# Four gathered tiles of each chunk fetched row by row from the queues of SyncE and ScalarE

### What is the reference?

```python
msg = jax.nn.relu(x[src] + edge_attr @ We + be)
aggr = jax.ops.segment_sum(msg, dst, num_segments=x.shape[0])
h = (1.0 + eps_gin) * x + aggr
h = jax.nn.relu(h @ W1 + b1) @ W2 + b2
h = jnp.where(h >= 0, h, NEG_SLOPE * h)
mu = jnp.mean(h, axis=-1, keepdims=True)
var = jnp.mean((h - mu) ** 2, axis=-1, keepdims=True)
h = (h - mu) / jnp.sqrt(var + LN_EPS) * gamma + beta
x = _layernorm(x + h, axis=-1)
```

### What does the change do?

In four of the five turns of a chunk (turns 0, 1, 2 and 4), one group's tile 6 is no longer gathered by GpSimd. ScalarE loads the tile's 128 node numbers into one partition of SBUF. SyncE (two tiles) and ScalarE (the other two) read them into registers, four at a time, and issue one DMA for each row of 64 floats. A tile's 128 rows are spread over 13 groups, 8 or 12 rows in each, after the engine's other work of the group. Before the group in which the tile is used, ScalarE copies it from `job_rows` into its place in `rows`, and VectorE waits for that copy. Tiles of chunk 0 stay with GpSimd: 50 tiles are moved in all. The buffer `past` now lies within `sq`.

```diff
+DIRECT_Q = {0: 3, 1: 2, 2: 4, 4: 1}
+DIRECT_TILE = TG - 2
+JOBS = sorted(DIRECT_Q)
+LISTED_AT = {4: 0, 2: 0, 1: 12, 0: 15}
+SP_JOBS = {4: 4, 1: 17}
+ACT_JOBS = {2: 1, 0: 17}
+JOB_GROUPS = 13
+AT_ONCE = 4
...
+        def has_direct(turn, q):
+            return turn.job is not None and q == DIRECT_Q[turn.job]
+
         def near_tiles(turn, q):
-            return TG - sum(of == q for of, _ in far_tiles(turn))
+            return TG - sum(of == q for of, _ in far_tiles(turn)) - has_direct(turn, q)
...
                 dve.wait_ge(far_row_ready, far_index(turn, q, TG - 1) + 2)
+            if has_direct(turn, q):
+                dve.wait_ge(job_placed[turn.job], turn.chunk + 1)
...
             nc.scalar.activation(msg[:, s, :], msg[:, s, :], ACT.Relu).then_inc(relu_done, 1)
+            after, q_after = at(turn, q, 1)
+            if has_direct(after, q_after):
+                act_place(act, after, q_after)
+
+        def act_place(act, turn, q):
+            j, at_job = turn.job, JOBS.index(turn.job)
+            act.wait_ge(job_loaded[j], 16 * P * turn.chunk)
+            act.wait_ge(rows_added, TURN * turn.n + q + 1)
+            nc.scalar.activation(rows[:, q % SLOTS, DIRECT_TILE * D:(DIRECT_TILE + 1) * D], job_rows[:, at_job, :],
+                                 ACT.Copy).then_inc(job_placed[j], 1)
...
+        def act_list(act, j, nth):
+            g = TURN * (TURNS_PER_CHUNK * nth + j) + DIRECT_Q[j]
+            act.wait_ge(job_placed[j], nth)
+            with nc.allow_non_contiguous_dma(reason="one node of each partition"):
+                act.dma_start(job_nodes[JOBS.index(j):JOBS.index(j) + 1, :],
+                              src[bass.ds(g, 1), :, DIRECT_TILE]).then_inc(nodes_loaded[j], 16)
+
+        def load_rows(eng, engine, j, nth, group):
+            batches, at_job = P // AT_ONCE, JOBS.index(j)
+            first, end = (k * batches // JOB_GROUPS * AT_ONCE for k in (group, group + 1))
+            if first == 0:
+                eng.wait_ge(nodes_loaded[j], 16 * nth)
+                eng.sem_inc(job_begun, 1)
+            _, nodes = nc.values_load_multi_w_load_instructions(
+                job_nodes[at_job:at_job + 1, first:end], engines=(engine,), min_val=0, max_val=N - 1,
+                skip_runtime_bounds_check_because="src holds the numbers of rows of x")
+            for p, node in zip(range(first, end), nodes):
+                eng.dma_start(job_rows[p:p + 1, at_job, :], x_be[bass.ds(node, 1), :]).then_inc(job_loaded[j], 16)
...
                     def far_turn(turn, chunk=None, i=0):
                         for q in range(TURN):
                             sp_index(sp, turn, q)
...
                                 sp_far(sp, *after, first_tile(*after))
+                            if chunk is not None:
+                                sp_jobs(sp, chunk, i * TURN + q)
...
+                        for i in range(2, TURNS_PER_CHUNK):
                             for q in range(TURN):
-                                act_messages(act, turn, q)
+                                act_messages(act, turns_of[i], q)
+                                act_jobs(act, c + 1, i * TURN + q)
```

More of the change, by code:

```diff
@@ L121 @@
     early_row: object = None
+    chunk: object = None
+    job: object = None
 def build(nc, x, xT, x_chunks, x_classes, src, dst, far_rows, far_cols, edges, consts, We, be, W1, b1, W2, b2,
@@ L166, in build @@
         far_keys = nc.dram_tensor("far_keys", (NFAR_ALL, P), I32, kind="Internal").ap()
+        job_nodes = sb("job_nodes", [len(JOBS), P], I32)
+        job_rows = sb("job_rows", [P, len(JOBS), D])
         x_be = nc.dram_tensor("x_be", (N, D), F32, kind="Internal").ap()
@@ L189, in build @@
         ln_eps = sb("ln_eps", [P, 1])
-        past = sb("past", [P, NG])
+        sq = sb("sq", [P, CW])
+        past = sq[:, 0:NG]
         counts = sb("counts", [P, 2])
@@ L197, in build @@
         y = sb("y", [P, CW])
-        sq = sb("sq", [P, CW])
         row_sum = sb("row_sum", [P, 2, BLOCKS])
@@ L217, in build @@
         class_added = sem("class_added")
+        nodes_loaded = {j: sem(f"nodes_loaded{j}") for j in JOBS}
+        job_begun = sem("job_begun")
+        job_loaded = {j: sem(f"job_loaded{j}") for j in JOBS}
+        job_placed = {j: sem(f"job_placed{j}") for j in JOBS}
         x_be_stored = [sem(f"x_be_stored{i}") for i in range(XB_BUFFERS)]
@@ L304, in chunk_turns @@
                     turn = replace(turn, doubles=(EARLY, LATE), early_row=NFAR + NLATE + chunk)
+                has_job = i in DIRECT_Q and not (isinstance(chunk, int) and chunk == 0)
+                turn = replace(turn, chunk=chunk, job=i if has_job else None)
                 got.append(turn)
@@ new lines, in nth_tile, with no_tile @@
+        def nth_tile(j, start, chunk):
+            return chunk + 1 if j * TURN + DIRECT_Q[j] < start else chunk
+        def no_tile(nth):
+            return isinstance(nth, int) and nth == 0
+        def act_list(act, j, nth):
[4 more added lines that the diff above has]
+                              src[bass.ds(g, 1), :, DIRECT_TILE]).then_inc(nodes_loaded[j], 16)
@@ new lines, in sp_jobs, with act_jobs @@
+        def sp_jobs(sp, chunk, at_group):
+            for j, start in SP_JOBS.items():
+                nth, group = nth_tile(j, start, chunk), at_group - start
+                if 0 <= group < JOB_GROUPS and not no_tile(nth):
+                    load_rows(sp, mybir.EngineType.SP, j, nth, group)
+        def act_jobs(act, chunk, at_group):
+            for j, listed in LISTED_AT.items():
+                nth = nth_tile(j, listed, chunk)
+                if at_group == listed and not no_tile(nth):
+                    act_list(act, j, nth)
+            for j, start in ACT_JOBS.items():
+                nth, group = nth_tile(j, start, chunk), at_group - start
+                if 0 <= group < JOB_GROUPS and not no_tile(nth):
+                    load_rows(act, mybir.EngineType.Activation, j, nth, group)
@@ L761, in _, with far_turn @@
                     sp_far(sp, first_chunk[FAR_TURN], 0, TG - 1)
-                    def far_turn(turn):
+                    def far_turn(turn, chunk=None, i=0):
                         for q in range(TURN):
@@ L772, in far_turn @@
                                 sp_far(sp, *after, first_tile(*after))
-                    for turn in first_chunk[FAR_TURN:]:
-                        far_turn(turn)
+                            if chunk is not None:
+                                sp_jobs(sp, chunk, i * TURN + q)
+                    for k in range(NCLASSES - XB_BUFFERS, NCLASSES):
+                        sp.wait_ge(x_be_stored[k % XB_BUFFERS], stored_by(k))
+                    for i in range(FAR_TURN, TURNS_PER_CHUNK):
+                        far_turn(first_chunk[i], 0, i)
                     with sp.Fori(0, NCHUNKS - 2) as c:
-                        for turn in whole_chunk(c):
-                            far_turn(turn)
+                        for i, turn in enumerate(whole_chunk(c)):
+                            far_turn(turn, c + 1, i)
                     for turn in left_turns():
@@ L842, in turns, with finishing_turns @@
                             act_messages(act, plain(n), q)
[L844 to L847, removed]
+                def finishing_turns(c, first, second, chunk=None):
+                    for q in range(TURN):
                         act_messages(act, first, q)
[L849 to L853, removed]
-                        act_messages(act, second, q)
[L855 to L860, removed]
+                        if q == 0:
+                            act_hidden(act, c)
+                        if q == 3:
+                            act_square(act, c, 0)
+                        if q == 4:
+                            act_root(act, c, 0)
+                        if chunk is not None:
+                            act_jobs(act, chunk, q)
+                    for q in range(TURN):
+                        act_messages(act, second, q)
+                        if q == 2:
+                            act_square(act, c, 1)
+                        if q == 3:
+                            act_root(act, c, 1)
+                        if q == 4:
+                            act_store(act, c)
+                        if chunk is not None:
+                            act_jobs(act, chunk, TURN + q)
                 def last_nodes(c):
@@ L878, in _ @@
                                 act_load_class(act, k + 2)
-                    turns(1, TURNS_PER_CHUNK)
+                    turns(1, FAR_TURN)
+                    for k in range(NCLASSES - XB_BUFFERS, NCLASSES):
+                        act.wait_ge(x_be_stored[k % XB_BUFFERS], stored_by(k))
+                    for i in range(FAR_TURN, TURNS_PER_CHUNK):
+                        for q in range(TURN):
+                            act_messages(act, first_chunk[i], q)
+                            act_jobs(act, 0, i * TURN + q)
```

(15 more changed lines are left out.)

### Where does the old version spend its time?

One profiled execution on the slowest core, in us unless ns is written; L12 is line 12 of the kernel. 1 busy time (PEld: TensorE's weight loads), 2 busy tenths in 40 slices (PEclk: granted clock), 3 DMA queues, 4 the chain that ended last, 5 costly groups with the idle time before them and its releaser, 6 DMA issues.

```text
span 3485.2 us, 65214 instructions
## 1 busy us (share of the span) xinstructions
PE 3308.0 (95%) x21664; PEld 2645.8 (76%) x21664; DVE 2222.4 (64%) x2907; ACT 346.7 (10%) x526; POOL 2613.1 (75%) x2759
## 2 busy tenths in 40 slices
PE   2699999999999999999999999999999999999996
PEld 1587778778777777787787777777787787787785
DVE  6566666666666666666666666667567567666665
ACT  2001001001001001001001011011011011011001
POOL 7777777777777777777777777777777777777775
PEclk9999999999999999999999999999999999999998
DMA  6222222222222222222222222222222222222221
GB/s 184 66 54 52 54 55 55 54 53 57 54 51 57 56 51 57 54 53 55 57 56 52 55 57 52 55 57 54 51 59 54 50 57 56 52 56 57 52 55 40
DMA packets 293594, 200.95 MB, mean 58 GB/s; under 512 B 131093, under 2 KB 246633, under 8 KB 292973
## 3 DMA queue, kind: packets, MB, share of 16 engines
q0 software_dynamic: 88160, 90.45, 13.0%
q1 hardware_dynamic: 198330, 92.75, 10.4%
q10 hardware_dynamic: 6738, 13.16, 1.3%
HBM read 189.44 MB, written 6.65 MB: 56 GB/s over the span
## 4 chain that ended last, share of the span: by engine, by line
PE 62%; DMA 11%; POOL 11%; issue 6%; DVE 5%; DVEq 1%; SPq 1%; POOLq 0%; ACT 0%
PE far_x L675 51%; POOL rows L260 11%; DMA rows<-x_be,index 6%; DMA index<-src_groups 5%; PE pre L357 5%; PE win L386 4%; DVE far_hot L662 2%; PE far_x L677 1%; DVE msg L374 1%; DVE wide_hot L686 1%; PE ps_node L428 1%; DVEq L407 1%; SPq L713 0%; PE ps_half L421 0%; PE ps_node L421 0%
## 5 line engine op out<-in xcount | busy, mean ns | idle before, releaser
L260 POOL DMA_INDIRECT rows<-x_be,index x2659 | 2516.4, 946 | 810.5 <-issue 744.0
L675 PE MATMUL far_x<-x_parts,far_hot 128*128 128x512 f32 x11232 | 2705.8, 397 | 0.0
L675 PEld LDWEIGHTS far_x<-x_parts,far_hot 128*128 128x128 f32 x11232 | 2078.9, 188 | 466.0 <-issue 4.8
L686 DVE TENSOR_TENSOR wide_hot<-far_x,far_mask 128x512 f32<-128x512 f32 x468 | 323.1, 690 | 877.9 <-PE far_x L677 866.5
L662 DVE TENSOR_TENSOR far_hot<-far_key,dve_const 128x1664 fp32r<-128x1664 int32 x468 | 879.4, 1879 | 2.3 <-DMA far_key<-far_keys 2.3
L393 ACT ACTIVATE msg<-msg 128x512 f32<-128x512 f32 x403 | 254.5, 631 | 2650.7 <-DVE msg L374 2650.7
L374 DVE TENSOR_TENSOR msg<-pre,rows 128x512 f32<-128x512 f32 x403 | 276.0, 685 | 247.4 <-DMA rows<-x_be,index 213.8
L357 PE MATMUL pre<-We_diag,edge 64*128 64x128 f32 x3224 | 295.5, 303 | 67.4 <-DVE msg L374 67.2
L357 PEld LDWEIGHTS pre<-We_diag,edge 64*128 64x128 f32 x3224 | 217.2, 191 | 172.1 <-issue 101.9
L692 DVE TENSOR_REDUCE rows<-wide_hot 128x64 f32<-128x512 f32 x468 | 321.2, 686 | 28.2 <-DVE wide_hot L686 2.8
L398 DVE TENSOR_TENSOR onehot<-dve_const,rel 128x512 f32<-128x512 f32 x403 | 276.0, 685 | 35.9 <-issue 21.0
(11 more groups left out here) (74 smaller groups left out, 306.5 us busy)
## 6 DMA issues: line engine op xcount, KB each, us to landing
edge<-edge_groups SPq DMA_DIRECT2D x403, 128.0 KB
rows<-x_be,index POOLq DMA_INDIRECT x2659
far_key<-far_keys SPq DMA_DIRECT2D x468, 64.0 KB
index<-src_groups SPq DMA_DIRECT2D x403, 4.0 KB
x_class<-x_classes ACTq DMA_DIRECT2D x13, 256.0 KB, 3.2
hT<-x_T ACTq DMA_DIRECT2D x2, 1568.0 KB, 15.1
xc<-x_chunks ACTq DMA_DIRECT2D x14, 224.0 KB
out<-y ACTq DMA_DIRECT2D x14, 224.0 KB, 3.0
```

Source lines behind the costliest of these rows:

```text
L260: pool.indirect_dma_start(out=rows[:, s, t * D:(t + 1) * D], out_offset=None, in_=of, in_offset=bass.IndirectOffsetOnAxis(ap=index[:, s, t ...
L675: nc.tensor.matmul(far_x[:, bank, :], far_hot[:, buffer, k, :], x_parts[:, part, k * CX:(k + 1) * CX], start=(k == 0 and part == 0), stop= ...
L686: nc.vector.tensor_tensor(far_picked[:], class_blocks(far_x[:, bank, :], CB), far_mask[:, bass.ds(far_table_row(turn, q, t), 1), :].to_bro ...
```

### How long did it take before?

| what | value |
|---|---|
| median of 3 runs | 3487.26 us (3485.49 to 3487.55) |
| profiled execution, its own time | 3487.03 us |
| span of the profile | 3485.2 us, mean granted clock 0.994 |
| TensorE (PE) busy | 3308.0 us, 95% |
| GpSimd (POOL) busy | 2613.1 us, 75% |
| VectorE (DVE) busy | 2222.4 us, 64% |
| ScalarE (ACT) busy | 346.7 us, 10% |
| indirect gathers from `x_be` | 2659, 946 ns each |

### What did the forecast say?

The prediction took GpSimd to be a little behind in most turns, with TensorE the floor close below. A gain of 45 us from TensorE's waits, less 3 us given back, led to 3,444 us, between 3,420 and 3,510.

### Faster or slower?

Run time went up by 5.2%.

The changed kernel takes 3668.96 us (3664.9 to 3672.28, 4 runs) against 3487.41 us for the kernel before on the same chip: a ratio of 1.052 (95% interval 1.0502 to 1.0538), 181.6 us slower.

The account below looks back on a forecast made before the run.

Parts of the forecast that it names:

- GpSimd as the limit, TensorE close below: In the loop, GpSimd fills 252.3 of 258 us and is a little behind; TensorE, busy 253.18 us, is the floor.
- three quarters: Share of TensorE's message waits, 4.8 us a chunk and 60 us over the run, expected to go: 45 us.
- A row of 0.6 us: On the issuing queues, one row transfer with its registers takes about 0.6 us, 256 per chunk and engine about 155 us.
- 210 of 253 us on SyncE: SyncE's load per chunk: about 155 us of row transfers and node loading plus 55 us of its own transfers.
- both fit: SyncE's 210 of 253 us and ScalarE's 25 us busy beside its 155 were both said to fit in a chunk.
- The case named for the other side: Rows cost 0.9 us, SyncE needs 285 us per chunk, key tables come late, time near 3,850 us; slower given 0.20.
- I give 3 us back in all: Twelve-row groups cost 7 us, as long as a short group; a late key table or Relu costs 3 us in all.

### Why the prediction missed

The prediction was 3,444 us, between 3,420 and 3,510; the measured time is 3668.96 us, slower where faster was forecast.

**The main cause** is where the row transfers stand in the two engines' lists. ScalarE's stood behind the square and the root of the norms, so a burst of 12 rows (4.84 us, and about 1 us to load the nodes) began only once VectorE had delivered what these two read, just as the next message became ready. Its Relu came 4 to 5 us late, twice per chunk. TensorE idled 100.9 us in 24 such waits, and behind them 24 matmuls took 6.7 to 7.9 us instead of 5.74; over the run the matmuls of this kind took 41.9 us more (2747.7 against 2705.8 us). Putting the same transfers ahead of the square, root and store took all 24 waits away and brought the ratio to the kernel before from 1.052 to 1.0183, 118 of 181 us.

**GpSimd as the limit, TensorE close below: right.** It was said that GpSimd is nearly full, that 50 gathers are worth 61 us of its time, and that 45 us of it would reach the end. In the kernel before, between 600 and 2160 us, GpSimd never paused over 0.32 us: one gather every 1.25 us, 204 in a chunk of 255.2 us. With each tile brought by one transfer instead of 128, all else as in the change, the ratio was 0.9883 (0.9866 to 0.9899): 41 us, close to the 45 forecast. The way there was only in part the one forecast: TensorE's waits for the message fell from 67.2 to 37.2 us, about half and not three quarters of them, and its busy time fell by 7.8 us (3308.0 to 3300.2).

**A row of 0.6 us, 210 of 253 us on SyncE, "both fit": too high for the row and the sum, right that they fit.** Twelve rows mostly took 4.83 us on SyncE's queue, 0.40 us each; loading a group's nodes into registers took a median of 0.74 us on SyncE and 0.95 us on ScalarE. That is about 0.5 us per row with its node, some 125 us per chunk and engine, and with the forecast 55 us of SyncE's own transfers about 180 instead of 210. The Trainium skill ("DMA: Bandwidth & Descriptors", section "Latency and other measured facts") gives a `tensor_load`, the instruction of these register loads, a floor of about 600 ns. The trace agrees roughly: the shortest took 683 ns on SyncE and 572 ns on ScalarE. The case named for the other side, 0.9 us per row and a saturated SyncE, is not what happened: SyncE still waited 929.7 us over the run for its turn to load key lists.

**"I give 3 us back in all" for lists or a Relu that come late: this is the step that failed.** Against the same kernel with the row transfers left out, the bursts cost about 6.4% (1.052 against 0.9883), some 220 us. The step compared an engine's total load with the chunk, and the length of a burst with that of a group. It did not ask what the engine waits for right before the burst, nor what stands right behind it. Three places answer for the loss, 118, 50 and 55 us in turn:

1. Behind square and root on ScalarE, as told: 118 us come back by order alone.
2. At the chunk's end. With no rows in the last two groups besides, the ratio fell from 1.0183 to 1.0037, 50 us. There SyncE's last burst delayed index and key lists, and GpSimd paused up to 6 us. ScalarE was late as well: its first Relu of a chunk needs a table load, which the waits show held back by more than the burst. ScalarE's table loads at L417 in the kernel after (total idle before them last):

```profile
L417 ACT ACT_TABLE_LOAD x12 | 15.4, 1283 | 106.5 <-issue 106.5
```

The same in the kernel with all rows left out:

```profile
L417 ACT ACT_TABLE_LOAD x12 | 15.4, 1283 | 4.6 <-issue 4.6
```

Even with no rows in the last groups these twelve loads had 39.7 us of idle time before them, 3.3 us each against 0.4 without rows. They stand right behind the jump back of ScalarE's loop, which with the rows holds 256 unrolled transfers. The instruction packets of the queue named q14 go from 170 to 352 with the rows and are 169 without. The Trainium skill ("Runtime: NRT & Kernel Launch", section "Instruction fetch mechanics") says that a taken branch to a target outside the fetched window stalls on a fetch of it. The 3.3 us agree with that, but no row shows the fetch itself. The jump alone is not where the time went. The same loads in the kernel that leaves out SyncE's rows and keeps ScalarE's, ahead of its waits and off the chunk's end:

```profile
L417 ACT ACT_TABLE_LOAD x12 | 15.4, 1283 | 40.0 <-issue 39.9
```

That kernel pays the same 3.3 us and is as fast (ratio 0.9878) as the one with all rows left out (0.9883).

3. On SyncE in the remaining groups, above all those with two far tiles. With SyncE's rows left out too the ratio went from 1.0037 to 0.9878, some 55 us: behind a burst of 5.2 us the index list came late, and GpSimd paused up to 4.21 us at a time. Its pauses came to 6.3 us per chunk, of which 2.9 us were left without SyncE's rows; it had been spared 5.0 us. ScalarE's 3,200 transfers were still made in that kernel: where they stand ahead of the waits and off the chunk's end, they cost nothing that shows.

With only SyncE's two tiles fetched row by row, in the order of the change, the kernel took 3522.93 us, with only ScalarE's two 3627.77 us. Both lose, 35 and 140 us, and together they account for 175 of the 181 us.

What stays open is whether shorter bursts, SyncE's rows kept out of the groups with two far tiles, or ScalarE's two tiles alone in the better order would turn the change into a gain; none of these was tried.

### What carries over to other kernels?

An engine with little busy time is not free: its instruction list is in order, and new work put into it delays whatever stands behind it. Before a burst is placed, look at what the engine waits for just ahead of it and who waits for what comes just behind it. Put the burst into the engine's idle time, ahead of its long wait, not behind it. When work moves away from the limiting engine, check that the engine which takes it does not also feed the limiting one: here, in the best order that was tried for real rows, SyncE's late index lists took back all that GpSimd was spared.

### What did the runs show of the hardware?

- A hardware-queue transfer of one row of 256 B held the issuing engine for about 0.40 us (twelve in 4.83 us on SyncE, 4.84 us on ScalarE; other bursts of twelve took 4.5 to 5.2 us). An indirect gather brings 128 rows in 1.25 us of GpSimd's time, where 128 single transfers take about 51 us of issue, an estimate from the 0.40 us. The Trainium skill ("DMA: Bandwidth & Descriptors", section "Issuing engines are not separate DMA queues") calls the time that it takes to initiate a DMA "usually small relative to the DMA itself". For transfers this small it was what counted here: the gathers beside them took 948 ns, as before, and the loss came and went with where the bursts stood in the issuing engines' lists.
- A pause of TensorE of about 4 us cost more than itself. The granted clock of the 8 us behind one of them was 0.81, and the 24 matmuls there took 7.11 us against 5.74.
